# Text layers: another order of the steps, one transposition for both halves' maxima, closing norms inside the steps, and two dummy products per step

**Profile.** One profiled execution on the slowest core, in us unless ns is written; L12 is line 12 of the kernel. 1 busy time (PEld: TensorE's weight loads), 2 busy tenths in 40 slices (PEclk: granted clock), 3 DMA queues, 4 the chain that ended last, 5 costly groups with the idle time before them and its releaser, 6 DMA issues. The chain is left out here.

```text
span 2333.3 us, 58591 instructions
## 1 busy us (share of the span) xinstructions
PE 2118.2 (91%) x20593; PEld 1661.5 (71%) x20593; DVE 1652.9 (71%) x4963; ACT 1356.3 (58%) x2778; POOL 991.5 (42%) x1522
## 2 busy tenths in 40 slices
PE   6999999955999999999999998199999996999998
PEld 5999999954777777777777776166666664665665
DVE  4655555435587777777777786668888875888888
ACT  2222222211588778787888886466666665666663
POOL 4333333211355555555555554733333324443342
PEclk8999999975599999999999997589999996999999
DMA  3000003000000000000000000000000000000000
GB/s 92 15 14 13 13 13 81 12 1 0 2 3 2 2 2 3 2 2 2 3 2 3 2 3 2 0 2 2 2 2 2 2 2 3 10 9 9 9 9 11
DMA packets 38893, 21.13 MB, mean 9 GB/s; under 512 B 28697, under 2 KB 38041, under 8 KB 38555
## 3 DMA queue, kind: packets, MB, share of 16 engines
q1 hardware_dynamic: 38654, 17.97, 3.1%
HBM read 14.60 MB, written 3.36 MB: 8 GB/s over the span
## 5 line engine op out<-in xcount | busy, mean ns | idle before, releaser
L452 PE MATMUL im_c<-im_a_hi,im_w 128*128 128x256 f32 (+2 forms) x1920 | 427.8, 317 | 14.5 <-POOL im_a_lo L362 14.5
L452 PEld LDWEIGHTS im_c<-im_a_hi,im_w 128*128 128x128 f32 x1920 | 321.0, 190 | 31.6 <-POOL im_a_lo L362 14.7
L452 PE MATMUL im_c<-im_a_lo,im_w 128*128 128x256 f32 (+2 forms) x960 | 303.1, 316 | 0.0
L932 DVE TENSOR_REDUCE tx_mpad<-tx_scores 77x8 fp32r<-77x616 f32 x256 | 202.1, 789 | 18.6 <-PE tx_maxT L1407 18.3
L1241 ACT ACTIVATE tx_PT<-tx_scores_t 77x624 f32<-77x624 f32 x256 | 174.2, 681 | 29.6 <-PE tx_scores_t L1421 28.6
L356 POOL TENSOR_TENSOR im_rstd<-im_var_eps,im_power 128x4 f32<-128x4 f32 x64 | 68.6, 1072 | 283.2 <-DVE im_var_eps L291 283.2
L452 PEld LDWEIGHTS im_c<-im_a_lo,im_w 128*128 128x128 f32 x960 | 182.6, 190 | 8.4
L285 DVE BATCH_NORM_STATS2 im_stats<-im_h 128x6 f32<-128x128 f32 (+1 forms) x192 | 47.6, 302 | 190.7 <-ACT im_h L397 111.1
L2398 PE MATMUL ex_y<-ex_wd,ex_H_hi 128*128 128x512 f32 (+1 forms) x512 | 172.6, 418 | 0.0
L1106 POOL TENSOR_TENSOR tx_KB<-tx_KF,tx_half_rows 128x624 fp32r<-128x624 f32 x128 | 157.1, 1227 | 34.5 <-PE tx_scores_t L1421 24.7
L1787 DVE TENSOR_REDUCE at_mpad<-at_scores 128x4 fp32r<-128x820 f32 (+1 forms) x128 | 129.4, 1011 | 43.3 <-PE at_scores L2007 43.2
(11 more groups left out here) (314 smaller groups left out, 5829.2 us busy)
## 6 DMA issues: line engine op xcount, KB each, us to landing
im_x<-x SPq DMA_DIRECT2D x16, 384.0 KB, 3.4
out<-h SPq DMA_DIRECT2D x32, 64.0 KB
tx_toks<-x_txt SPq DMA_DIRECT2D x1, 1925.0 KB
im_raw<-L_tok_conv_w SPq DMA_DIRECT2D x1, 1280.0 KB, 8.6
out<-h SPq DMA_DIRECT2D x32, 38.5 KB
im_raw<-L_tok_conv_w SPq DMA_DIRECT2D x1, 960.0 KB, 4.6
im_raw<-L_tok_conv_w SPq DMA_DIRECT2D x1, 640.0 KB, 5.8
tx_raw_W<-L_txt_W SPq DMA_DIRECT2D x2, 256.0 KB, 6.5
```

The costliest lines, as they stand in the source:

```text
L452: last = pe.matmul(acc[:, :, d0:d1], w[c][:, slot, part], img[:, b0_:b1_, d0 + shift:d1 + shift, kj:kj + J], start=opens, stop=closes)
L932: dve.tensor_reduce(mpad[0:R].rearrange("p t (g m r) -> p g t m r", g=PAIRS, r=GROUP)[:, :, :, :, 3 * DH], scores[0:R, :, 0:WIDE].rearrang ...
```

**Starting point.**

- time, three runs: 2341.99, 2347.82, 2332.95 us; median 2341.99 us
- the profiled execution: 2335.49 us, span 2333.3 us, mean granted clock 0.921
- busy share of the span: TensorE 91%, weight loads 71%, VectorE 71%, ScalarE 58%, GpSimd 42%
- TensorE's granted clock, text steps: 0.50 from 580 to 620 us, 0.69 from 620 to 640, 1.00 from 640 to 720, 0.91 to 1.00 from 720 to 900, 1.00 from 1320 to 1420, 0.74 from 1420 to 1440, 0.56 from 1440 to 1480

**Reference program.**

```python
x = emb[tokens] + positional_encoding(77, 64)          # (64 samples, 77, 64)
for i in range(4):                                      # layers
    q = heads(x @ Wq[i] + bq[i]); k = v = heads(x @ Wv[i] + bv[i])   # 8 heads of 8
    attn = softmax(einsum('bhqd,bhkd->bhqk', q, k) / sqrt(8))
    o = einsum('bhqk,bhkd->bhqd', attn, v)
    x = x + layer_norm(o @ Wo[i] + bo[i], ln1_g[i], ln1_b[i])
    h = gelu(x @ W1[i] + b1[i])                         # 256 wide
    x = x + layer_norm(h @ W2[i] + b2[i], ln2_g[i], ln2_b[i])
out = layer_norm(x, fin_g, fin_b)                       # the closing norm
```

**Change tried.** Each engine's step lists its parts in another order, and some parts run for another unit than before: the second norm follows one step later, and unit n is transposed and projected in step n+1. The maxima of both halves of the heads go into two neighbouring columns of one padded tile, which one transposition turns; the indicator rows of the keys' biases are set so that the one result serves both halves. Two products of 128x128 by 512 bf16 columns with a constant tile, whose result is overwritten, precede the value projection and the second feed-forward product in each step. The closing norms are run inside the steps, one quad each, with a third buffer.

```diff
--- before.py
+++ after.py
-def text_branch(p, inputs, ident, h_txt):
+def text_branch(p, inputs, ident, warm, h_txt):
...
         QP = sb("QP", [P, 2, TENSORS, SP_TXT], F32R)
-        mpad = sb("mpad", [R, TENSORS, P], F32R)
+        mpad = sb("mpad", [R, P], F32R)
         power = sb("power", [P, QUAD])
...
             row_index = tmp("row_index", [P, 1], I32)
-            steps = tmp("steps", [P, 5])
+            steps = tmp("steps", [P, 7])
             word = tmp("word", [VOCAB, 1], I32)
...
                     dve.wait_ge(masks, 4)
-                    for k, edge in enumerate((DH, 2 * DH, 3 * DH, 3 * DH + 1)):
+                    for k, edge in enumerate((DH, 2 * DH, 3 * DH, 3 * DH + 1, 3 * DH + 2)):
                         dve.tensor_scalar(steps[:, k:k + 1], row_in_group[:], float(edge), None, ALU.is_ge)\
                             .then_inc(masks, 1)
-                    dve.wait_ge(masks, 8)
+                    dve.wait_ge(masks, 9)
...
-                    dve.tensor_tensor(steps[:, 4:5], steps[:, 2:3], steps[:, 3:4], ALU.subtract).then_inc(masks, 1)
-                    dve.wait_ge(masks, 11)
+                    dve.tensor_tensor(steps[:, 5:7], steps[:, 2:4], steps[:, 3:5], ALU.subtract).then_inc(masks, 1)
+                    dve.wait_ge(masks, 12)
                     dve.wait_ge(inputs.small_loaded, inputs.N_SMALL * 16)
                     dve.tensor_tensor(cols_all[:, :, 4:6], cols_all[:, :, 4:6],
-                                      steps[:, 4:5].unsqueeze(1).broadcast_to([P, LAYERS, 2]), ALU.add)\
+                                      steps[:, 5:7].unsqueeze(1).broadcast_to([P, LAYERS, TENSORS]), ALU.add)\
                         .then_inc(ones_set, 1)
...
         neg_mean, neg_mean_rstd = sb("neg_mean", [R, 2, QUAD]), sb("neg_mean_rstd", [R, 2, QUAD])
-        fin_yn, fin_var_eps, fin_rstd = sb("fin_yn", [R, 2, QUAD, D]), sb("fin_var_eps", [R, 2, QUAD]), sb("fin_rstd", [R, 2, QUAD])
+        fin_yn, fin_var_eps, fin_rstd = sb("fin_yn", [R, 3, QUAD, D]), sb("fin_var_eps", [R, 2, QUAD]), sb("fin_rstd", [R, 2, QUAD])
         stats, mean_var = sb("stats", [R, 2, QUAD, 6]), sb("mean_var", [R, 2, QUAD, 2])
...
         scores_t = p.psum(ctx, "tx_scores_t", [P, PAIRS, 512])
-        maxT = p.psum(ctx, "tx_maxT", [P, TENSORS, SP_TXT])
+        maxT = p.psum(ctx, "tx_maxT", [P, SP_TXT])
...
                             dve.wait_ge(max_turned, nb)
-                        dve.tensor_reduce(mpad[0:R].rearrange("p t (g m r) -> p g t m r", g=PAIRS, r=GROUP)[:, :, :, :, 3 * DH],
+                        dve.tensor_reduce(mpad[0:R].rearrange("p (g m r) -> p g r m", g=PAIRS, r=GROUP)[:, :, 3 * DH:3 * DH + TENSORS],
                                           scores[0:R, :, 0:WIDE].rearrange("p g (t m s) -> p g t m s", t=TENSORS, s=SP_TXT)
...
                             dve.wait_ge(scored_t, nb - 1)
-                        dve.tensor_tensor(QP[:, b % 2, :, 0:R], maxT[:, :, 0:R], QF[:, q % 2, :, b, 0:R].bitcast(F32),
-                                          ALU.add).then_inc(q_set, 1)
+                        dve.tensor_tensor(QP[:, b % 2, :, 0:R], maxT[:, 0:R].unsqueeze(1).broadcast_to([P, TENSORS, R]),
+                                          QF[:, q % 2, :, b, 0:R].bitcast(F32), ALU.add).then_inc(q_set, 1)
...
                 def normalise_o(q, pair):
...
                 def fin_gains(q):
                     dve.wait_ge(fin_normed, q + 1)
-                    dve.tensor_tensor(fin_yn[:, q % 2], fin_yn[:, q % 2], fin_g[:].unsqueeze(1).broadcast_to([R, QUAD, D]),
+                    dve.tensor_tensor(fin_yn[:, q % 3], fin_yn[:, q % 3], fin_g[:].unsqueeze(1).broadcast_to([R, QUAD, D]),
                                       ALU.mult).then_inc(fin_gain, 1)
...
                 def fin(q):
...
                     dve.tensor_scalar(fin_var_eps[:, q % 2], mean_var[:, q % 2, :, 1], EPS, None, ALU.add).then_inc(fin_var, 1)
-                    if q >= 1:
-                        fin_gains(q - 1)
...
                 def step(n):
+                    normalise_o(n - 4, 1)
+                    scale_y(n - 6)
+                    join_max(n - 3, 3)
+                    find_max(n - 2, 0)
+                    sum_squares_y(n - 6)
+                    cut_k(n - 1, 1)
+                    scale_a(n - 4)
+                    find_max(n - 2, 1)
+                    join_max(n - 2, 0)
+                    cut_q(n - 1, 1)
+                    cut_k(n - 1, 0)
+                    sum_squares_a(n - 4)
                     find_max(n - 2, 2)
+                    normalise_o(n - 3, 0)
                     join_max(n - 2, 1)
+                    cut_q(n - 1, 0)
+                    sum_y(n - 6)
+                    find_max(n - 2, 3)
                     set_v(n - 1)
-                    sum_squares_a(n - 4)
-                    normalise_o(n - 3, 1)
-                    find_max(n - 2, 3)
                     join_max(n - 2, 2)
-                    sum_squares_y(n - 5)
-                    scale_y(n - 5)
-                    join_max(n - 2, 3)
-                    sum_y(n - 5)
-                    cut_k(n, 1)
                     sum_a(n - 4)
-                    scale_a(n - 3)
-                    normalise_o(n - 2, 0)
-                    cut_q(n, 1)
-                    find_max(n - 1, 0)
-                    cut_k(n, 0)
-                    join_max(n - 1, 0)
-                    find_max(n - 1, 1)
-                    cut_q(n, 0)
...
                     dve.memset(squares[:, :, :, D:D + 1], D * EPS).then_inc(outs_cleared, 1)
-                for n in range(N + 2):
+                for n in range(N + 9):
                     step(n)
-                fin(0)
-                step(N + 2)
-                sum_squares_a(N - 1)
-                sum_a(N - 1)
-                for q in range(1, 4):
-                    fin(q)
-                sum_squares_y(N - 2)
-                scale_y(N - 2)
-                sum_y(N - 2)
-                for q in range(4, 6):
-                    fin(q)
-                sum_squares_y(N - 1)
-                scale_y(N - 1)
-                sum_y(N - 1)
-                for q in range(6, U):
-                    fin(q)
-                fin_gains(U - 1)
+                    last = n - (N - U) - 6
+                    if 0 <= last < U:
+                        fin(last)
+                    if 2 <= last < U + 2:
+                        fin_gains(last - 2)
...
             def _(pool):
...
                 def fin_add(q):
                     pool.wait_ge(fin_gain, q + 1)
-                    pool.tensor_tensor(quads(q), fin_yn[:, q % 2], fin_b[:].unsqueeze(1).broadcast_to([R, QUAD, D]), ALU.add)\
+                    pool.tensor_tensor(quads(q), fin_yn[:, q % 3], fin_b[:].unsqueeze(1).broadcast_to([R, QUAD, D]), ALU.add)\
                         .then_inc(fin_done, 1)
...
                 def fin(q):
...
                         .then_inc(fin_scale, 1)
-                    if q >= 1:
-                        fin_add(q - 1)
...
                 def step(n):
                     cut_f(n - 5)
-                    shift_a(n - 3)
+                    shift_y(n - 6)
+                    shift_a(n - 4)
+                    power_y(n - 6)
                     split_k(n - 1, 1)
-                    shift_y(n - 5)
+                    split_k(n - 1, 0)
                     cut_x(n)
-                    split_k(n - 1, 0)
                     power_a(n - 4)
-                    power_y(n - 5)
-
-                for n in range(N + 3):
+
+                for n in range(N + 9):
                     step(n)
-                fin(0)
-                cut_f(N - 2)
-                power_a(N - 1)
-                shift_y(N - 2)
-                cut_f(N - 1)
-                for q in range(1, 4):
-                    fin(q)
-                power_y(N - 2)
-                shift_y(N - 1)
-                for q in range(4, 6):
-                    fin(q)
-                power_y(N - 1)
-                for q in range(6, U):
-                    fin(q)
-                fin_add(U - 1)
+                    last = n - (N - U) - 7
+                    if 0 <= last < U:
+                        fin(last)
+                    if 2 <= last < U + 2:
+                        fin_add(last - 2)
...
             def _(act):
...
                 def fin(q):
                     act.wait_ge(fin_scale, q + 1)
-                    if q >= 2:
-                        act.wait_ge(fin_done, q - 1)
+                    if q >= 3:
+                        act.wait_ge(fin_done, q - 2)
                     for b in range(QUAD):
-                        last = act.activation(fin_yn[:, q % 2, b], quads(q)[:, b], ACT.Identity,
+                        last = act.activation(fin_yn[:, q % 3, b], quads(q)[:, b], ACT.Identity,
                                               bias=neg_mean_rstd[:, q % 2, b:b + 1], scale=fin_rstd[:, q % 2, b:b + 1])
...
                 def step(n):
+                    square_y(n - 6)
```

(106 more changed lines are left out.)

**Predicted.** The prediction took TensorE as the limit in the text layers. It summed 2342 - 42 (steps) - 3 (slow opening) - 7 (closing norms) = 2290 us, 8 times in 10 within 2258 to 2338.

**Effect.** Faster: a run takes 3.4% less time than it did.

The changed kernel takes 2258.45 us (median of four runs, 2252.50 to 2274.41), against 2338.98 us before (median of the three runs above and a fourth): ratio 0.9663, 95% interval 0.9600 to 0.9727, so 3.4% faster. The profiled execution has a span of 2261.8 us and a mean granted clock of 0.915, no higher than before.

A forecast was written before the change was run, and what follows sets the result against it.

The forecast's parts named there:

- The closing norms: Ten norms alone after the last layer, 23 us; spread over steps all but 7 go, 9 given back: net -7.
- The opening: Slow start of the kernel, clock 0.50 up to about 620 us: the change may give 3 us.
- 42 us for some 60 steps: Text-layer steps: an average step of 13.0 instead of 13.7 us, over some 60 steps, -42 us.
- The step's limit: In text layers TensorE limits; its idle 0.6 us a step can shrink by half: 12.6 us at full clock.
- the old step: Step before the change: 12.91 us at full clock, about 14.1 between 850 and 900 us, 13.7 on average.
- Transpositions against dummies: In each step four transpositions less save some 0.5 us, two dummy products add 0.4 to 0.8: about cancel.
- The dummies and the clock: In the steps, dummy products keep the granted clock higher, though not everywhere: average step 13.0 instead of 13.7 us.
- The rival: In each step TensorE waits for VectorE or ScalarE, 0.5 us more over 64 steps: 2374 us; slower by over 1%: 0.10.

**Why the forecast of 2290 us held, and which of its reasons did not.**

**Main cause.** The new order of the steps made the kernel faster. With the order and the spread closing norms alone, no dummy products and the two transpositions of before, the kernel took 2248.4 us against 2334.4 us before. In the one execution of it that was profiled (2233.3 us, its fastest) a step took 11.44 us on average over the first 49, against 13.51 us. With the same instructions at full clock a step fell from 12.91 to 11.44 us (-1.47), and the clock no longer dipped (-0.60): 2.07 x 49 = 101 us. In the changed kernel the dummies took 13 us of that back, so that the first 49 steps gave 88.3 us. The closing norms, moved into the last 14 steps, cost 35.4 us there and gave 22.5 us behind them. The opening gave 3.5 us and the later stages cost 7.4 us. That makes 71.5 us between the profiled executions; the medians differ by 80.5 us.

**The direction and the range were right, the range by luck.** The time of 2258.45 us lies half a us inside the low edge of 2258 to 2338, and two of the four runs lie below it. The gain was under-estimated: 80.5 us against 52. Two errors of the sum stood against each other: the 49 steps gave 88.3 us where it had 42 us for some 60 steps, and the closing norms with the later stages cost 20.3 us where it had a gain of 7. Only the opening came as forecast (3.5 us against 3).

**The step's limit was misread.** The forecast took TensorE, busy 96% of the time, for the limit, and allowed the order only half of its 0.6 us of idle time a step. The order alone gave 1.47 us a step at full clock. The busy time itself fell from 61.98 to 56.56 us in five steps with the same products, so it had not been the least time that the products need. The idle time of the weight loads, 3.16 us a step before and 2.00 after, shows 1.17 us of the 1.47. This is the term of the forecast that was furthest off. It also took the old step for 13.7 us on average, and 14.1 between 850 and 900 us, from counts of products; the starts give 13.51, and 13.28 and 14.02 in turn.

**Transpositions against dummies.** It said that four transpositions less (0.5 us) and two dummies more (0.4 to 0.8 us) about cancel. With the clock at 1.00 the four transpositions are worth 0.00 to 0.07 us a step: the changed kernel with two of them for each sample took 2261.1 us. The dummies cost 0.24 us a step in the new order and 0.39 in the old. But the transpositions count for more than their own time. In the old order, taken away alone, they let the clock dip less often, and the kernel took 2320.7 us against 2334.4; in the new order without dummies the kernel took 2221.3 us with one for each sample and 2248.4 us with two. Where the latter 27 us lie stays open.

**The dummies and the clock.** It expected the dummies to keep the clock up. Without them the changed kernel had a granted clock of 1.00 in the same steps and took 2221.3 us, 37 us less: a step of 11.44 instead of 11.68 us, and an opening shorter by 14.6 us. In the old order dummies alone did lift the clock to 1.00, but what they gave they cost: 2333.4 against 2335.3 us. So they answered a need of the old order that the new one, at a clock of 1.00 without them, no longer has.

**The closing norms.** Forecast: a net 7 us saved. Spreading them did take 22.5 us off the end, but inside the steps they cost 35.4 us against before. Put behind the steps again, with all else kept, they made the kernel 13.3 us faster (2245.1 us). The forecast had their work right, some two us a step on VectorE and ScalarE, and priced it at 9 us in all. What it left out is that this work stands ahead of results that TensorE waits for. In the first such step VectorE's statistics came before, and TensorE waited 0.70 us; in each of the nine steps after that four closing activations stood on ScalarE ahead of a copy, and it waited 1.20 us, in eight of them another 0.38 us for VectorE. The granted clock fell to 0.69, first within 3 us of the 0.70 us wait, and those eight steps took 17.06 us instead of 11.68. That the norms inside the steps bring the clock down is shown by the run without them there; that they do it through these waits is the order of events only.

**The rival** (waits in each step that hold the clock down, 2374 us) came true only where the closing norms run: in about a dozen of 64 steps, nine of them of 16.5 us or more.

**What to carry to other kernels.**

Price a reordering from the weight loads' idle time and from starts, not from the share of time in which TensorE counts as busy: here that busy time fell by 9% with the same products. Put dummy products in only after the order is settled and weigh them by a run without them, since a dense order may hold the clock alone. Work that is moved from a tail into full steps should stand behind whatever the limiting engine waits for, on every engine that takes a share of it; here about 1.6 us of waiting a step went with a lower clock and steps longer by 5.4 us.

**What the runs showed of the hardware.**

With the closing norms inside the steps TensorE's granted clock was 0.69 from 1250 to 1300 us, though the engine was busy 90% of that stretch and its longest wait was 1.20 us. 0.69 is a mean: in stretches of 1 us the clock was 1.00 from 1204 to 1205 us, 0.99 in the next and 0.50 in the two after it. The Trainium skill's page TensorE: Matmul & The Clock Gate, section What's actually happening, names two states of the clock, full and half, and these stretches agree.

A dummy product was busy 378 ns but lengthened a full-clock step by 0.12 us (11.68 - 11.44 for two) in the new order, and by 0.20 us in the old.

VectorE's product of two 77x256 SBUF tiles takes 0.42 us behind the steps and mostly 0.95 us inside them. The two rows are all instances in the kernel with its norms behind and in the changed kernel (shortest, median and longest in ns); the timeline rows under them are of the changed kernel.

```profile
L1010 DVE TENSOR_TENSOR tx_fin_yn<-tx_fin_yn,tx_fin_g x16: 414/422/422, 1360.4 to 1394.0; 77x256 f32<-77x256 f32 x16
```

```profile
L1010 DVE TENSOR_TENSOR tx_fin_yn<-tx_fin_yn,tx_fin_g x16: 409/952/957, 1233.8 to 1420.9; 77x256 f32<-77x256 f32 x16
...
1233.78 0.95 DVE L1010 TENSOR_TENSOR tx_fin_yn<-tx_fin_yn,tx_fin_g 77x256 f32<-77x256 f32 x1
...
1233.72 0.72 POOL L1109 TENSOR_TENSOR tx_y_shifted<-h,tx_rows_all 77x256 f32<-77x256 f32 x1
```

GpSimd reads SBUF in the same 0.7 us. All eleven products of 0.95 us start about 0.05 us into this GpSimd instruction, and none of the five short ones does. The Trainium skill's page SBUF — State Buffer, section SBUF: two separate sides, says that a VectorE instruction with two SBUF inputs and a GpSimd instruction that reads SBUF lock each other out for a whole instruction. These rows go that way, but not all do. In the kernel with its norms behind, thirteen of the sixteen products start while another GpSimd instruction that reads SBUF is running, a power of 77x4 elements, six of them lie wholly inside it, and all take 0.42 us all the same:

```profile
1371.17 1.01 POOL L1134 TENSOR_TENSOR tx_fin_rstd<-tx_fin_var_eps,tx_power 77x4 f32<-77x4 f32 x1 [0.39 <-DVE tx_fin_var_eps L1030]
...
1371.61 0.42 DVE L1010 TENSOR_TENSOR tx_fin_yn<-tx_fin_yn,tx_fin_g 77x256 f32<-77x256 f32 x1 [0.52 <-ACT tx_fin_yn L1250]
```

So here a GpSimd instruction did not keep VectorE out for its whole length; the longer time went with the GpSimd instruction that reads 77x256 elements. Times on GpSimd are rough, and no run was made to part the two.
